# The last pointwise layer of a fused convolution block: one fp32 matmul, or three fp32r matmuls on high and low parts

## The edit

The gated tile `gate2` gets a high part (a new ScalarE copy) and a low part (a new GpSimd subtraction), pw4's weights get two parts once at the start, and pw4's matmul becomes three, issued one slot later than before. VectorE's sum with the result moves one slot later with it, and VectorE's write of a `gate2` buffer now waits for the low part of the block two before, in place of its matmul.

```diff
+        part2 = sb("part2", [P, 2, 2, N], F32R)
+        wbd4_part = sb("wbd4_part", [P, 2, P], F32R)
...
+            def gate2_lo(b, j):
+                n = b * TAIL + j
+                pool.wait_ge(g2_hi_ready, n + 1)
+                pool.tensor_tensor(part2[:, j % 2, 1, :], gate2[:, j % 2, :], part2[:, j % 2, 0, :],
+                                   ALU.subtract).then_inc(g2_parts, 1)
+                pool.wait_ge(g2_parts, n + 1)
...
                     if tail and 0 <= i - FFN_AT + 1 < TAIL:
                         x2_lo(b - 1, i - FFN_AT + 1)
+                    if tail and 0 <= i - FFN_AT - 2 < TAIL:
+                        gate2_lo(b - 1, i - FFN_AT - 2)
...
             def ffn_block(b, j):
                 n = b * TAIL + j
-                if j >= 2:
-                    pe.wait_ge(gate2_ready, n - 1)
-                    if j >= 4:
-                        pe.wait_ge(sum_ready, n - 3)
-                    nc.tensor.matmul(bank[3 + j % 2][:, :], wbd4[:, :], gate2[:, j % 2, :], start=True,
-                                     stop=True).then_inc(pw4_done, 1)
+                if j >= 3:
+                    o = j - 3
+                    pe.wait_ge(g2_parts, n - 2)
+                    if o >= 2:
+                        pe.wait_ge(sum_ready, n - 4)
+                    for t, (wt, dt) in enumerate(((1, 0), (0, 0), (0, 1))):
+                        mm = nc.tensor.matmul(bank[3 + o % 2][:, :], wbd4_part[:, wt, :], part2[:, o % 2, dt, :],
+                                              start=(t == 0), stop=(t == 2))
+                    mm.then_inc(pw4_done, 1)
...
-                    if tail and FFN_AT <= i < FFN_AT + TAIL + 2:
+                    if tail and FFN_AT <= i < FFN_AT + TAIL + 3:
...
+            def gate2_hi(b, j):
+                n = b * TAIL + j
+                act.wait_ge(gate2_ready, n + 1)
+                if not (isinstance(b, int) and b == 0 and j < 2):
+                    act.wait_ge(pw4_done, n - 1)
+                nc.scalar.activation(part2[:, j % 2, 0, :], gate2[:, j % 2, :], ACT.Copy).then_inc(g2_hi_ready, 1)
...
                     if tail and 0 <= i - FFN_AT + 1 < TAIL:
                         x2_hi(b - 1, i - FFN_AT + 1)
+                    if tail and 0 <= i - FFN_AT - 2 < TAIL:
+                        gate2_hi(b - 1, i - FFN_AT - 2)
...
+                    prep(nc.vector.tensor_copy(wbd4_part[:, 0, :], wbd4[:, :]))
+                    prep(nc.vector.tensor_tensor(wbd4_part[:, 1, :], wbd4[:, :], wbd4_part[:, 0, :], ALU.subtract))
...
                 if not (isinstance(b, int) and b == 0 and j < 2):
-                    dve.wait_ge(pw4_done, n - 1)
+                    dve.wait_ge(g2_parts, n - 1)
...
-                    if tail and 0 <= i - FFN_AT - 2 < TAIL:
-                        add_ffn(b - 1, i - FFN_AT - 2)
+                    if tail and 0 <= i - FFN_AT - 3 < TAIL:
+                        add_ffn(b - 1, i - FFN_AT - 3)
```

More of the change, by code:

```diff
@@ L266, in build @@
         x2_parts = sem("x2_parts")
+        g2_hi_ready = sem("g2_hi_ready")
+        g2_parts = sem("g2_parts")
         pw2_done = sem("pw2_done")
```

## The program it belongs to

```python
y = ln2d(x, ln1_w, ln1_b)
y = pw(y, pw1_w, pw1_b)                  # 64 -> 128 channels
y = dwconv3(y, dw_w, dw_b)               # depthwise 3 x 3
y = simple_gate(y)                       # y1 * y2, back to 64 channels
s = y.mean(axis=(2, 3), keepdims=True)
w = jax.nn.sigmoid(pw(s, sca_w, sca_b))
y = pw(y * w, pw2_w, pw2_b)
x = x + beta1 * y
y2 = ln2d(x, ln2_w, ln2_b)
y2 = pw(y2, pw3_w, pw3_b)                # 64 -> 128 channels
y2 = simple_gate(y2)
y2 = pw(y2, pw4_w, pw4_b)                # the layer of the change: 64 -> 64
return x + beta2 * y2
```

## Where the time went without the edit

| what | value |
|---|---|
| median of three runs | 4085.89 us |
| the profiled execution: its time, its span | 4086.53 us, 4084.7 us |
| TensorE matmuls, busy | 4007.9 us, 98% of the span |
| VectorE, ScalarE, GpSimd, busy | 63%, 56%, 35% of the span |
| chain of work that ended last: TensorE; L925 in it | 93%; 5% |
| L667, GpSimd, low part of a pw3 input, mean of one | 1284 ns |
| L1118, ScalarE, high part of a pw3 input (timeline) | 0.61 to 0.64 us |
| 2371 to 2454 us: TensorE, ScalarE, GpSimd busy, of 83.00 us | 82.82, 50.53, 47.55 us |
| last batch: VectorE's gate ends, next L934 starts | 4057.59 us, 4057.74 us |

### Profiler output for the unedited kernel

The page is one execution under the profiler, slowest core; times in us unless marked ns, Lnnn a source line. Parts: engine busy times, 40 slices in busy tenths (PEclk is TensorE's granted clock), DMA queues, the critical chain, the costliest instruction groups (busy, mean ns, idle before and its releaser), DMA issues.

```text
span 4084.7 us, 130023 instructions
## 1 busy us (share of the span) xinstructions
PE 4007.9 (98%) x49346; PEld 3121.2 (76%) x49346; DVE 2582.0 (63%) x4571; ACT 2290.3 (56%) x3561; POOL 1410.4 (35%) x1104
## 2 busy tenths in 40 slices
PE   7999999999999999999999999999999999999996
PEld 7999999999999997666666666666666666666662
DVE  7566666666666666566666666666666666665666
ACT  4777777777777774354454454454454454454453
POOL 3111111111111113344454454454454454454442
PEclk9999999999999999999999999999999999999998
DMA  2354445544545445744644644644644544544532
GB/s 66 87 139 131 131 132 132 132 131 131 132 132 131 131 132 138 162 109 95 146 108 94 145 108 94 145 108 95 144 108 97 143 109 98 140 110 98 139 95 64
DMA packets 366562, 486.49 MB, mean 119 GB/s; under 512 B 30304, under 2 KB 292704, under 8 KB 341856
## 3 DMA queue, kind: packets, MB, share of 16 engines
q1 hardware_dynamic: 363504, 484.86, 48.0%
q10 hardware_dynamic: 2928, 0.24, 0.0%
HBM read 350.78 MB, written 134.22 MB: 119 GB/s over the span
## 4 chain that ended last, share of the span: by engine, by line
PE 93%; DVE 3%; ACT 2%; issue 1%; POOL 0%; DMA 0%; DVEq 0%; ACTq 0%; SPq 0%; POOLq 0%
PE bank L897 25%; PE bank L707 19%; PE bank L880 13%; PE bank L699 13%; PE bank L934 6%; PE bank L692 6%; PE bank L916 5%; PE bank L925 5%; PE bank L886 1%; ACT rawc L1017 1%; DVE gate L1521 1%; ACT t_gate L1104 1%; DVE w_rows_b L1568 0%; DVE gate L1214 0%; ACT t_gate L1131 0%
## 5 line engine op out<-in xcount | busy, mean ns | idle before, releaser
L897 PE MATMUL bank<-split,w_hi 128*128 128x512 f32 x4608 | 1210.7, 408 | 0.0
L658 POOL TENSOR_TENSOR split<-rawc,split 64x640 fp32r<-64x640 f32 (+1 forms) x512 | 785.1, 1533 | 792.2 <-DVE split L1413 752.7
L897 PEld LDWEIGHTS bank<-split,w_hi 128*128 128x128 f32 x4608 | 835.0, 190 | 189.8 <-issue 19.5
L1280 DVE TENSOR_TENSOR gate<-gate,bank 128x512 f32<-128x512 f32 x1024 | 634.6, 681 | 497.8 <-ACT gate L1040 497.5
L1104 ACT ACTIVATE t_gate<-bank,col_o 64x512 f32<-64x512 f32 x512 | 350.7, 685 | 1029.1 <-PE bank L897 1025.3
L1492 DVE SCALAR_TENSOR_TENSOR gate<-bank,col_o,t_gate 64x512 f32<-64x512 f32 x512 | 379.4, 743 | 756.0 <-ACT t_gate L1104 714.0
L707 PE MATMUL bank<-t_out,gate 128*64 128x67 f32 x24576 | 799.0, 223 | 2.2 <-ACT gate L1049 2.2
L707 PEld LDWEIGHTS bank<-t_out,gate 128*64 128x64 f32 x24576 | 763.0, 136 | 35.4 <-issue 1.5
L699 PE MATMUL bank<-t_out,res 64*128 64x134 f32 x8192 | 772.5, 278 | 1.2 <-DVE gate L1280 1.2
L699 PEld LDWEIGHTS bank<-t_out,res 64*128 64x128 f32 x8192 | 722.0, 187 | 19.1 <-issue 1.3
L613 POOL TENSOR_TENSOR res<-res,rawc 128x512 f32<-128x512 f32 x256 | 268.6, 1049 | 1252.5 <-PE bank L692 1244.0
(11 more groups left out here) (149 smaller groups left out, 2993.6 us busy)
## 6 DMA issues: line engine op xcount, KB each, us to landing
rawc<-l_out SPq DMA_DIRECT2D x192, 576.0 KB, 7.3
res<-in_x SPq DMA_DIRECT2D x256, 256.0 KB, 3.1
l_out<-res SPq DMA_DIRECT2D x256, 256.0 KB, 2.3
stage<-l_out SPq DMA_DIRECT2D x512, 128.0 KB, 3.0
res<-l_out SPq DMA_DIRECT2D x128, 512.0 KB, 6.9
out_y<-t_out SPq DMA_DIRECT2D x256, 256.0 KB, 3.4
rawc<-l_out SPq DMA_DIRECT2D x64, 544.0 KB, 6.3
stage<-in_L_conv_pw_w ACTq DMA_DIRECT2D x4, 32.0 KB, 3.7
```

The costliest lines, as they stand in the source:

```text
L658: pool.tensor_tensor(low, rawc[lanes, slot, half * HALF_ROWS + lo:half * HALF_ROWS + hi, :], low, ALU.subtract).then_inc(split_done, 1)
L897: mm = nc.tensor.matmul(acc[:, :], w_hi[:, t, :], window(slice(0, P), i % 2, t), start=False, stop=(t == 8), skip_group_check=True)
L1280: nc.vector.tensor_tensor(zc, zc, Z_BANKS[2 * i + c][:, :], ALU.max).then_inc(z_ready, 1)
```

## Timing with the edit

The edit cost 0.92% of the run time.

The kernel after takes 4123.3 us (median of four runs, 4120.66 to 4124.86) against 4085.9 us before: a ratio of 1.0092, 95% interval 1.0079 to 1.0104. It is slower by 37 us. The profiled execution has a span of 4122.3 us, against 4084.7.

The account below looks back on a forecast made before the run. TensorE was taken to bound the slots: 3.4 us saved per batch, less waits, net 0.4, so 6 us over 15 batches, 3 us back in the last; sum about 4083, named 4080 us, range 4056 to 4095.

Parts of the forecast that it names:

- TensorE bounds these slots, and the last batch gains nothing: TensorE is busy for nearly all of the slots; VectorE's gate paces the last batch, so 240 of 256 blocks gain.
- The new matmuls save 0.21 us a block: In pw4, three matmuls at the taps' pace take 0.74 us instead of 0.95, saving 50 us over 240 blocks.
- The ScalarE copy lies in the stretch ahead of the gate and makes TensorE wait: The 0.61 us copy delays VectorE's gate; TensorE waits 1.1 us at slot 25, 0.7 at 17 and 21, 2.5 per batch.
- The GpSimd subtraction slows the casts by 0.15 us each time: The subtraction runs beside VectorE's casts and may slow them, adding 0.15 us three times.
- my strongest way to slower: GpSimd's extra work slows VectorE's casts 0.5 us each time; waits exceed 4 us per batch; 4098 us; chance of slower 0.16.
- No other wait: The sum counted new TensorE waits in convolving batches only for VectorE's gate, at slots 17, 21 and 25.
- The last batch gives back 3 us: The last batch gets one more slot with copy, subtraction and matmuls on the path, costing 3 us.

## Looking back

### Why the prediction was wrong

Forecast was 4080 us, between 4056 and 4095, from a saving in the matmuls of 50 us nearly used up by waits for VectorE. Measured were 4123.3 us, against 4085.9 before. A batch is 32 slots, and the numbers of slots below are places in it.

- *TensorE bounds these slots, and the last batch gains nothing*: right in the main. With both preparations left out the kernel took 4063.9 us, 20 us less than before, and its last batch 92.6 us against 94.4.
- *The new matmuls save 0.21 us a block*: too much. From the start of pw4 to the start of pw3 it went from 0.95 to 0.78 us or 0.79, so about 0.16 us, 38 us in 240 blocks in place of 50. I had taken the pace of nine taps in a row (0.74 us for three); three by themselves, with other operands before and behind, take 0.04 us more.
- *The ScalarE copy lies in the stretch ahead of the gate and makes TensorE wait*: right in kind, too large in size. Adding the copy alone to the three matmuls cost 19 us, where I had put waits of 2.5 us a batch, 38 us. With it the waits for the gate were 0, 0.35 and 0.85 us at slots 17, 21 and 25, where I had 0.7, 0.7 and 1.1.
- *The GpSimd subtraction slows the casts by 0.15 us each time*: this is the step that failed. Next to it two casts take 2.66 us in place of 1.71, and the gate behind them comes that much later, because VectorE and GpSimd stand for each other. Adding the subtraction to the three matmuls and the copy took the kernel from 4082.6 to 4123.3 us. Cutting just the subtractions that run beside the casts brought it to 4092.0 us: the casts went to 1.57 us, and TensorE's waits behind them from 1.07 to 0 and from 1.46 to 0.38 us. Cutting those one slot earlier left it at 4123.7 us. **That is the main cause of the measured outcome: about 32 us (1.0092 - 1.0013 = 0.79% of 4086), from GpSimd and VectorE standing for each other.** I had the mechanism as my strongest way to slower, at 0.5 us on each of three pairs of casts and 4098 us. It is 0.95 to 1.1 us on the pairs at slots 16 and 20, and nothing at slot 24, where the subtraction starts behind the first cast and the second, of 128 x 1152, took its usual 1.3 us beside it. That rival had waits of over 4 us a batch, and 4.05 were measured, but this is luck: 0.66 of them is the wait for the split below, which it did not have.
- *No other wait*: wrong. Moving pw4 one slot later empties slot 15 and makes TensorE stand 0.66 us at slot 16 for GpSimd's split (a low part of the convolution's input), 10 us in 15 batches; it is there with both preparations left out too, and not with both added to the kernel before, where pw4 keeps its slot.
- *The last batch gives back 3 us*: it gave back 10.3. The extra slot at its end is near what I had put, 3.7 us: from the start of the last pw3 to the end of the kernel it is now 13.3 us, before 9.6. The other 7 us are in the pace of the blocks ahead of it, which I had put at nothing. Two stretches of the last batch, first after, then before (the columns are start and end, length, busy us of PE, PEld, DVE, ACT and POOL, granted clock, DMA share, GB/s):

```profile
4048.00:4095.00 47.00, 33.68 (x97) 17.30 (x93) 23.24 (x31) 27.58 (x44) 26.83 (x22) 0.50 0.18 46
```

```profile
4040.00:4070.00 30.00, 18.02 (x72) 7.58 (x72) 18.98 (x27) 16.72 (x26) 11.56 (x9) 1.00 0.27 70
```

At 0.50, the lower level of 1.2 GHz, a block took 4.16 us in both kernels (after 4063.72 to 4067.88, before 4024.41 to 4028.57). Before, the first four groups of pw3 in that batch took 1.65 us each and the next 0.96, and a block at 1.00 then took 3.48 (4057.74 to 4061.22); after, the first twelve took 1.65. But the clock is not the whole of it. In the kernel after, the one block that lies wholly at 1.00 took 4.06 us, not 3.48 (4097.00 to 4101.06), because VectorE's write of the gate stood for the subtraction:

```profile
4097.00 0.97 PE L951 MATMUL bank<-part,w_part 64*128 64x512 f32 x6 [0.78 <-DVE gate L1550]
...
4099.40 1.51 DVE L1550 SCALAR_TENSOR_TENSOR gate<-bank,bias,t_gate 64x512 f32<-64x512 f32 x2 [1.76 <-POOL part L679]
...
4101.06 1.32 PE L951 MATMUL bank<-part,w_part 64*128 64x512 f32 x6 [0.69 <-DVE gate L1550]
```

What kept the clock down was not tried. With neither preparation the last batch took 92.6 us, with the copy 96.4, with both 104.7.

Taken one after another in the runs: matmuls and later slot -20 us, copy +19, subtraction +40. These must come to the whole, so their sum proves nothing; it is 39 and not 37 because the kernel before took 4084.4 us beside those runs and 4085.9 beside the kernel after. How the price divides between the two preparations depends on their order: with the subtraction added first it is +83 and the copy -24. Of the 40, about 32 are won back with the subtractions beside the casts cut, and this does not hang on the order; most of the rest is in the last batch (102.7 us in that run's profile, 96.4 with the copy alone).

### What to carry to other kernels

Before work is given to an engine that looks idle (GpSimd was busy 35% of the time), look at what VectorE does at that moment: beside the SBUF-to-SBUF casts of 128 x 1280 the two took turns, and a GpSimd instruction of 1.3 us cost VectorE up to 1.1 us. If VectorE's next result is what TensorE waits for, put the GpSimd work elsewhere, even if only a few of its instructions meet a cast. And read slack to the slot: TensorE at 98% had 0.1 to 0.6 us of it in three slots of 32, and behind those three stood 3.4 of the 4.05 us of new waits a batch.

### What the runs showed of the hardware

- A cast of 128 x 1280 from fp32 to fp32r takes 0.83 us undisturbed and 1.83 us when a GpSimd subtraction starts 0.15 us ahead of it; when the cast is 0.21 us ahead, it keeps its 0.83 and the subtraction takes 1.77 in place of 1.29. A cast of 128 x 1152 took 1.30 us beside a subtraction and 1.29 without, so it was not held.
- A small shift elsewhere turns the price over: without the ScalarE copy, which had held the subtraction back, TensorE's wait behind that cast was 1.87 us in place of 0.86. The kernel took 4146.8 us, 24 us more than with the copy; about 13 of these are a batch's 155.4 us in place of 154.5, and most of the rest went with a clock that fell in some batches.
- A GpSimd subtraction of 128 x 8 in place of 128 x 512 still stood 0.69 us beside a cast, and took 0.2 us where no cast was near.
- An fp32 matmul of 128x128 by 128x512 (two instructions) took 0.95 us to the next start, three fp32r ones of that shape 0.78: the gain of three products over one fp32 matmul is only 0.16 us, less than the two preparations need on other engines (0.63 and 1.29 us).
